# Sampling attention: keys and values prepared two blocks ahead in four buffers, spreads issued before shifts, biases as three bfloat16 rows

## The diff under test

Keys and values are projected, copied, subtracted, split and shifted for block b + 2 instead of b + 1, into four buffers instead of two, with two semaphores for the shifts instead of one. SyncE issues the five spreads of block b + 2 before the shift. GpSimd weighs first and then turns in and splits. TensorE sums the context in two halves, at octs 3 and 5 instead of 1, projects out at oct 8 instead of 3, and turns the cell rows at oct 1 instead of 5; ScalarE's copies and VectorE's update move to match, and the rows are placed one block earlier. In four places (ffn0, a1_off, a1_kv, a1_out; the first attention stays as it was) the bias matmul is bfloat16: three ones rows times three bfloat16 parts of the bias, which GpSimd forms once, in the first stage.

```diff
@@ stage_attention0, pool @@
+        for b in range(GB):
+            prepare(0, b)
+        own = core.const["part_rows"]
+        nc.gpsimd.tensor_copy(part[0], core.bias_all).then_inc(split, 1)
...
+        nc.gpsimd.tensor_tensor(core.all_parts, part[0], part[2], ALU.add).then_inc(core.parts_set, 1)
+        with p.Fori(1, G) as g:
@@ stage_fourier_ffn, pe (the same in a1_off, a1_kv and a1_out) @@
-                    ins = nc.tensor.matmul(out, core.ones_row, core.bias["ffn0"], start=False, stop=True)
+                    ins = nc.tensor.matmul(out, core.three_rows, core.bias_parts["ffn0"], start=False, stop=True)
@@ stage_attention1 @@
-    kvs = [arena.take(3 * GT, BF16) for _ in range(2)]
+    kvs = [arena.take(3 * GT, BF16) for _ in range(GB)]
...
-    kvx = core.counter("a1_kvx", 32 * GB)
+    kvx = [core.counter(f"a1_kvx{i}", 16 * GB) for i in range(2)]
@@ pool @@
         def sample_weights(g, b):
             p.wait_ge(pwd.sem, pwd.at(g, b + 1))
+            p.wait_ge(vpd.sem, vpd.at(g, b))
...
         def step(g, b):
-            if more(g, b + 2):
-                turn_in(g, b + 2)
-            if more(g, b + 1):
-                split_kv(g, b + 1)
             if b and more(g, b - 1):
                 sample_weights(g, b - 1)
                 weigh_values(g, b - 1)
+            if more(g, b + 3):
+                turn_in(g, b + 3)
+            if more(g, b + 2):
+                split_kv(g, b + 2)
@@ sp @@
         def step(g, b):
-            if more(g, b + 1):
-                shift_kv(g, b + 1)
             if more(g, b + 2):
                 spread_places(g, b + 2)
+                shift_kv(g, b + 2)
@@ pe @@
             for m in range(OCTS):
                 sample(g, b * OCTS + m)
-                if m == 1 and more(g, b + 1):
-                    project_kv(g, b + 1)
-                if m == 1 and b >= 2:
-                    sum_ctx(g, b - 2)
-                if m == 3 and b >= 2:
+                if m == 1 and more(g, b + 2):
+                    project_kv(g, b + 2)
+                if m in (3, 5) and b >= 2:
+                    sum_ctx(g, b - 2, (m - 3) // 2)
+                if m == 8 and b >= 2:
                     project_out(g, b - 2)
...
-                if m == 5 and more(g, b + 2):
+                if m == 1 and more(g, b + 2):
                     turn_rows(g, b + 2)
@@ act @@
-            a.wait_ge(gat.sem, gat.at(g, (b - 1) * OCTS))
+            a.wait_ge(gat.sem, gat.at(g, (b - 3) * OCTS))
...
             if b and more(g, b - 1):
                 copy_values(g, b - 1, NK - 1)
-            if b >= 2:
-                copy_ctx(g, b - 2)
-            if b and more(g, b - 1):
                 exps(g, b - 1)
...
-            if more(g, b + 1):
-                high_part(g, b + 1)
+            if more(g, b + 2):
+                copy_rows(g, b + 2)
+                high_part(g, b + 2)
             copy_values(g, b, 0)
             copy_values(g, b, 1)
...
             copy_values(g, b, 2)
+            if b >= 2:
+                copy_ctx(g, b - 2)
@@ dve @@
             key_products(g, b, 0)
+            if more(g, b + 2):
+                rest_part(g, b + 2)
             if more(g, b + 1):
-                rest_part(g, b + 1)
                 onehot(g, b + 1, 0)
             if b:
                 weights(g, b - 1, c)
-            if b % GB == 2 and more(g, b + 2):
-                place_rows(g, b + 2)
-            if b >= 2:
-                update(g, b - 2)
...
                 if k == 3 and b % GB == 1 and more(g, b + 3):
                     cells(g, b + 3, c)
+                    place_rows(g, b + 3)
+            if b >= 2:
+                update(g, b - 2)
```

More of the change, by code:

```diff
@@ L282, in stage_attention0 @@
     aoT = arena.take(P)
+    N = sum(BIAS_ROWS.values())
+    left = arena.take(N)
+    part = [arena.take(N, BF16) for _ in range(3)]
+    split = core.sem("a0_split")
     w_in = core.sem("a0_w_in")
@@ L326, in prepare @@
                 .then_inc(ct.sem, 1)
-        with p.Fori(0, G) as g:
+        for b in range(GB):
+            prepare(0, b)
+        own = core.const["part_rows"]
+        nc.gpsimd.tensor_copy(part[0], core.bias_all).then_inc(split, 1)
+        p.wait_ge(split, 1)
+        nc.gpsimd.tensor_tensor(left, core.bias_all, part[0], ALU.subtract).then_inc(split, 1)
+        p.wait_ge(split, 2)
+        nc.gpsimd.tensor_copy(part[1], left).then_inc(split, 1)
+        p.wait_ge(split, 3)
+        nc.gpsimd.tensor_tensor(part[2], left, part[1], ALU.subtract).then_inc(split, 1)
+        p.wait_ge(split, 4)
+        for i in range(3):
+            nc.gpsimd.tensor_tensor(part[i], part[i], own[:, i:i + 1].to_broadcast([P, N]), ALU.mult).then_inc(split, 1)
+        p.wait_ge(split, 7)
+        nc.gpsimd.tensor_tensor(part[0], part[0], part[1], ALU.add).then_inc(split, 1)
+        p.wait_ge(split, 8)
+        nc.gpsimd.tensor_tensor(core.all_parts, part[0], part[2], ALU.add).then_inc(core.parts_set, 1)
+        with p.Fori(1, G) as g:
             for b in range(GB):
@@ L581, in pe @@
         fns["pe"](t)
+        t.wait_ge(core.parts_set, 1)
         t.wait_ge(w_in, 16)
@@ L715, in parts @@
     def parts(b):
-        return kvs[b % 2].rearrange("p (s i n) -> p s i n", s=3, i=2)
+        return kvs[b % GB].rearrange("p (s i n) -> p s i n", s=3, i=2)
     def load(s):
@@ L767, in step @@
                 weigh_values(g, b - 1)
+            if more(g, b + 3):
+                turn_in(g, b + 3)
+            if more(g, b + 2):
+                split_kv(g, b + 2)
         turn_in(0, 0)
         turn_in(0, 1)
+        turn_in(0, 2)
         split_kv(0, 0)
+        split_kv(0, 1)
         step(0, 0)
@@ L776, in sp @@
     def sp(s):
-        s.wait_ge(kzero, 2)
+        s.wait_ge(kzero, GB)
         def shift_kv(g, b):
             s.wait_ge(kvl.sem, kvl.at(g, 2 * (b + 1)))
-            s.dma_start(parts(b)[0:MOST, :, 1], parts(b)[1:MOST + 1, :, 0]).then_inc(kvx.sem, 16)
-            s.dma_start(parts(b)[MOST:P - 1, :, 1], parts(b)[MOST + 1:P, :, 0]).then_inc(kvx.sem, 16)
+            s.dma_start(parts(b)[0:MOST, :, 1], parts(b)[1:MOST + 1, :, 0]).then_inc(kvx[b % 2].sem, 16)
+            s.dma_start(parts(b)[MOST:P - 1, :, 1], parts(b)[MOST + 1:P, :, 0]).then_inc(kvx[b % 2].sem, 16)
         def spread_places(g, b):
@@ L794, in step @@
         def step(g, b):
-            if more(g, b + 1):
-                shift_kv(g, b + 1)
             if more(g, b + 2):
                 spread_places(g, b + 2)
+                shift_kv(g, b + 2)
         shift_kv(0, 0)
         spread_places(0, 0)
+        shift_kv(0, 1)
         spread_places(0, 1)
@@ L825, in offsets @@
                 nc.tensor.matmul(out, qpT[:, i * P:(i + 1) * P], woff, start=True, stop=False)
-                ins = nc.tensor.matmul(out, core.ones_row, core.bias["a1_off"], start=False, stop=True)
+                ins = nc.tensor.matmul(out, core.three_rows, core.bias_parts["a1_off"], start=False, stop=True)
             ins.then_inc(off.sem, 1)
@@ L840, in project_kv @@
             nc.tensor.matmul(out, cT[:, at:at + P], wkv, start=True, stop=False)
-            nc.tensor.matmul(out, core.ones_row, core.bias["a1_kv"], start=False, stop=True).then_inc(kvp.sem, 1)
+            nc.tensor.matmul(out, core.three_rows, core.bias_parts["a1_kv"], start=False, stop=True).then_inc(kvp.sem, 1)
         def turn_rows(g, b):
@@ L853, in sample @@
             if m == 0:
-                t.wait_ge(kvx.sem, kvx.at(g, 32 * (b + 1)))
+                t.wait_ge(kvx[b % 2].sem, kvx[b % 2].at(g, 32 * (b // 2 + 1)))
             if m % 2 == 0:
@@ L857, in sample @@
                 t.wait_ge(hot.sem, hot.at(g, c + 1))
-            k5 = kvs[b % 2].rearrange("p (s i k e) -> p s i k e", s=3, i=2, k=2)
+            k5 = kvs[b % GB].rearrange("p (s i k e) -> p s i k e", s=3, i=2, k=2)
             for j in range(8):
@@ L866, in sample, with sum_ctx @@
             ins.then_inc(gat.sem, 1)
[L868 to L872, removed]
+        def sum_ctx(g, b, half):
+            if half == 0:
+                t.wait_ge(vpd.sem, vpd.at(g, b + 1))
+                t.wait_ge(cxc.sem, cxc.at(g, b))
+                t.wait_ge(xd.sem, xd.at(g, b))
+            for r in range(half * NK, (half + 1) * NK):
                 ins = nc.tensor.matmul(bank[7][:, 0:P], pv[:, r * P:(r + 1) * P], core.ident,
                                        start=r == 0, stop=r == 2 * NK - 1)
-            ins.then_inc(cxt.sem, 1)
+            if half == 1:
+                ins.then_inc(cxt.sem, 1)
         def project_out(g, b):
@@ L879, in project_out @@
             nc.tensor.matmul(bank[7][:, P:2 * P], cxT, wo, start=True, stop=False)
-            nc.tensor.matmul(bank[7][:, P:2 * P], core.ones_row, core.bias["a1_out"], start=False, stop=True) \
+            nc.tensor.matmul(bank[7][:, P:2 * P], core.three_rows, core.bias_parts["a1_out"], start=False, stop=True) \
                 .then_inc(yd.sem, 1)
@@ L884, in step @@
             if not more(g, b):
-                sum_ctx(g, b - 2)
```

(30 more changed lines are left out.)

## What the kernel has to compute

```python
x = x + L0_xattn(ln(x), ctx, ctx);  x = x + L0_ffn(ln(x))     # ffn: fft, sparse weights, ifft, + bias
x = x + L1_xattn(ctx, ctx, ln(x), mask)                       # the sampling attention
x = x + L1_ffn(ln(x));  x = x + L2_xattn(...);  x = x + L2_ffn(...);  x = x + L3_xattn(...);  x = x + L3_ffn(...)

# L1_xattn, per batch (32), 16 heads of 8, NK = 5 samples per query and head
K = k @ Wk.T + bk;  V = v @ Wv.T + bv;  Qp = q @ Wq.T + bq
off = Qp @ Woff.T + boff
loc_x = mod(ref + off + loc, sign_lens)            # ref = -3 .. 1
ix = ((loc_x / (key_len - 1) * 2 - 1 + 1) * key_len - 1) / 2
x0 = floor(ix);  dx = ix - x0
sk = 0.5 * ((1 - dx) * gather0(Kh, x0) + dx * gather0(Kh, x0 + 1))   # rows out of range are zero
sv = 0.5 * ((1 - dx) * gather0(Vh, x0) + dx * gather0(Vh, x0 + 1))
attn = softmax(einsum(Qh / sqrt(8), sk))           # over the 5 samples
out = (einsum(attn, sv) @ Wo.T) + bo
```

## Where the time went without the edit

| | |
|---|---|
| time, median of 3 (lowest, highest) | 2923.21 us (2913.49, 2930.59) |
| the profiled execution's own time | 2911.52 us |
| its span | 2909.7 us |
| busy in the span: PE, PEld | 1996.3 us (69%), 1611.6 us (55%) |
| DVE | 1587.1 us (55%) |
| ACT | 926.5 us (32%) |
| POOL | 1172.3 us (40%) |
| mean granted TensorE clock | 0.814 of full speed |
| first and last sampling matmul (L863) | 405.2, 862.1 us |
| first and last bias matmul of the Fourier stage (L598) | 342.9, 363.3 us |

### Profiler output for the unedited kernel

One profiled execution on the slowest core, in us unless ns is written; L12 is line 12 of the kernel. 1 busy time (PEld: TensorE's weight loads), 2 busy tenths in 40 slices (PEclk: granted clock), 3 DMA queues, 4 the chain that ended last, 5 costly groups with the idle time before them and its releaser, 6 DMA issues.

```text
span 2909.7 us, 67644 instructions
## 1 busy us (share of the span) xinstructions
PE 1996.3 (69%) x21992; PEld 1611.6 (55%) x21993; DVE 1587.1 (55%) x4478; ACT 926.5 (32%) x2717; POOL 1172.3 (40%) x1231
## 2 busy tenths in 40 slices
PE   3999857887882795599999964955333275877760
PEld 2666647787772464377777753643222144766650
DVE  3666569999975334655555554445565651222225
ACT  2333212221222242356666621312222113444430
POOL 1000123333335444222222223221677763777771
PEclk9999868888885898599999975985555578898985
DMA  2000035665543122000000031112111333333326
GB/s 84 1 0 1 6 124 194 199 210 194 190 158 127 48 72 85 16 1 0 0 0 0 0 134 49 34 43 83 44 49 49 89 95 87 104 96 97 98 54 260
DMA packets 149020, 231.02 MB, mean 79 GB/s; under 512 B 32815, under 2 KB 109163, under 8 KB 147243
## 3 DMA queue, kind: packets, MB, share of 16 engines
q1 hardware_dynamic: 123747, 181.87, 19.8%
q0 software_dynamic: 25088, 46.59, 4.8%
HBM read 172.82 MB, written 60.02 MB: 80 GB/s over the span
## 4 chain that ended last, share of the span: by engine, by line
PE 39%; issue 19%; DVE 14%; POOL 14%; ACT 6%; DMA 4%; SPq 2%; DVEq 1%; POOLq 0%; ACTq 0%
POOL m_sorted_x L1985 8%; POOL m_y L2008 4%; ACT scratch L1435 3%; PE psum L2138 3%; PE psum L1324 2%; PE psum L2132 2%; PE psum L432 2%; PE psum L2158 2%; PE psum L1333 2%; PE psum L1349 2%; PE psum L453 2%; PE psum L1377 2%; PE psum L863 2%; DVE scratch L2477 2%; DVE scratch L1055 1%
## 5 line engine op out<-in xcount | busy, mean ns | idle before, releaser
L1985 POOL DMA_INDIRECT m_sorted_x<-scratch x352 | 342.7, 973 | 128.5 <-issue 103.7
L2454 DVE COPY scratch<-psum 88x512 f32<-88x512 f32 (+2 forms) x156 | 107.3, 688 | 419.6 <-PE psum L2145 414.1
L2008 POOL DMA_INDIRECT m_y<-xnT,scratch x224 | 220.2, 983 | 220.2 <-ACT xnT L2250 142.7
L863 PE MATMUL psum<-scratch 128*128 128x32 bf16 x7680 | 218.6, 179 | 69.7 <-issue 34.2
L1220 POOL TENSOR_TENSOR scratch<-scratch 128x1024 f32<-128x1024 f32 x64 | 121.4, 1897 | 351.9 <-DVE scratch L1268 351.9
L863 PEld LDWEIGHTS psum<-scratch 128*128 128x128 bf16 x7680 | 214.1, 97 | 79.9 <-issue 70.0
L2138 PE MATMUL psum<-scratch,xnT 128*128 x784 | 187.6, 384 | 89.1 <-issue 60.9
L2008 POOL DMA_INDIRECT m_y<-scratch x200 | 196.6, 983 | 95.8 <-issue 47.9
L1435 ACT ACTIVATE scratch<-psum,scratch 128x128 f32<-128x128 f32 x512 | 179.7, 376 | 136.1 <-DVE scratch L1261 136.1
L2138 PEld LDWEIGHTS psum<-scratch,xnT 128*128 128x128 f32 x784 | 134.8, 209 | 116.6 <-issue 106.6
L2158 PE MATMUL psum<-scratch 88*128 (+2 forms) x1248 | 174.2, 284 | 26.7 <-DVE scratch L2454 9.3
(11 more groups left out here) (334 smaller groups left out, 4901.3 us busy)
## 6 DMA issues: line engine op xcount, KB each, us to landing
scratch<-a_places SPq DMA_DIRECT2D x160, 512.0 KB, 6.4
scratch<-m_sorted_x SPq DMA_DIRECT2D x432, 65.0 KB, 1.8
scratch<-m_y SPq DMA_DIRECT2D x16, 1024.0 KB, 5.6
scratch<-in_m_up SPq DMA_DIRECT2D x1, 5808.0 KB
m_sorted_x<-scratch POOLq DMA_INDIRECT x352
m_sorted_x<-in_m_pad SPq DMA_DIRECT2D x83, 65.0 KB, 2.5
scratch<-scratch SPq DMA_DIRECT2D x32, 168.0 KB, 2.6
scratch<-in_ctx SPq DMA_DIRECT2D x2, 2048.0 KB, 12.0
```

What stands on the lines that cost most here:

```text
L863: ins = nc.tensor.matmul(sampled[c % 4][:, h * 4 * DH:(h + 1) * 4 * DH], hots[b % 2][:, at:at + P], k5[:, s, :, :, h * DH:(h + 1) * DH], s ...
L1985: nc.gpsimd.indirect_dma_start(out=sorted_x, out_offset=bass.IndirectOffsetOnAxis(ap=index[i][:, n:n + 1], axis=0), in_=staged[i][:, n * R ...
L2008: nc.gpsimd.indirect_dma_start(out=y_rows, out_offset=bass.IndirectOffsetOnAxis(ap=y_index[q][:, i:i + 1], axis=0), in_=ys[q % RING][:, i ...
L2454: nc.vector.tensor_copy(hTs[u % 2][0:rows], bank[6 + u % 2][0:rows, :]).then_inc(hc.sem, 1)
```

## A guess before measuring

VectorE was taken to set the pace in the sampling attention, busy 52.23 of 57 us. Gains of 18.7 and 5 us less costs of 2 and 6 us gave about 16 us: 2907 us, range 2886 to 2930.

## Measured

New time over old: 1.0058, so slower.

The changed kernel takes 2937.49 us (median of 7 runs, 2934.31 to 2944.51), the kernel before 2922.26 us in the same comparison: 1.0058 times as long, 95% interval 1.0046 to 1.0071. It is slower by 15 to 17 us (15.2 us between the medians), and 2907 us had been predicted. The profiled execution has a span of 2933.1 us, against 2909.7.

A forecast was written before the change was run, and what follows sets the result against it.

The forecast's parts named there:

- TensorE had slack: Sampling attention: TensorE works 46.56 of 57 us against VectorE's 52.23, so most of the bias work there counts nothing.
- Preparing two blocks ahead takes that wait away: Sampling loop: VectorE's rest-part subtraction no longer waits for ScalarE's copy of keys and values, minus 18.7 us over 30 blocks.
- TensorE's wait for the shifted rows: Sampling attention: TensorE's 27.4 us of waits for shifted rows go, but VectorE hides them, so they count nothing.
- The cheaper biases: Fourier stage and ahead of the first block: bfloat16 bias matmuls gain an estimated 5 us; in the loop, nothing.
- The two extra zeroed buffers: Ahead of the loop: two more zeroed buffers and a second block prepared give back 2 us.
- Contention with GpSimd: Sampling loop: GpSimd's splits, now beside one-hots 2 to 4, cost 0.2 us a block, 6 us in all.
- The other side: Sampling loop: splits hold up one-hots, 13 us; with the opening's cost about 2937 us; chance of slower 0.12.

## Review

### Why the prediction was wrong

**What was forecast.** 2907 us, faster, from a gain of 18.7 us by a vanished wait, 5 us by cheaper biases off the loop, less 2 us for more buffers and 6 us for contention with GpSimd. Measured were 2937.49 us, 1.0058 times the kernel before.

**The main cause: the context order, which the prediction gave no cost at all.** The change sums the context at octs 3 and 5, projects it at oct 8, and lets ScalarE copy it behind the sampled values of piece 2. That copy waits for VectorE, so TensorE waits for VectorE in mid block: 51.4 us in all, up to 7.9 us at once. It is then late at the end of its loop, where it also has gaps of 3.1 to 3.7 and 2.3 to 2.6 us, and VectorE's key products wait for sampled pieces, 19.0 us over the stage where there had been 2.4. With ScalarE's copy alone moved one place earlier in the changed kernel, it took 2925.90 us instead of 2937.49. With this order alone put into the kernel before, that kernel took 2934.22 us instead of 2917.96. (There the gap at the loop's start was 5.5 to 6.1 us and one step in four bore all of the loss, so the likeness to the changed kernel's 15 to 17 us is in part luck.) The prediction held that TensorE had slack, 46.56 us busy of 57. That was true of its busy time, but slack in busy time is lost once an engine is made to wait in order for the engine that it feeds.

**"Preparing two blocks ahead takes that wait away": it did not.** This was the prediction's one large gain, 18.7 us. VectorE's wait for ScalarE's copy of the key/value projection was 18.7 us and is 20.0 us. The projection, the copy and the subtraction all moved to block b + 2 together and kept their places within the step. ScalarE still copies behind its exponentials, which wait for VectorE's scores of the block before; TensorE's projection had been ready before that. So the wait was mostly not one for a block that came too late. Only the split and the shift behind the subtraction gained a block: TensorE's wait for the shifted rows fell from 27.4 to 1.8 us, and as forecast it bought nothing that shows. The price of the wait was right: in the changed kernel with the context copied earlier and the bias parts formed later, VectorE's subtraction was put after the first one-hot, the wait fell from 14.1 to 0.3 us and the kernel from 2922.44 to 2908.95 us.

**The cheaper biases.** The prediction counted nothing for them in the loop, and about 5 us ahead of it. The key/value bias fell from two passes of 523 ns to one of 322. The Fourier stage, from first to last bias matmul, went from 20.2 to 18.7 us, so 1.5 us and not most of 5: the row it was worked out from was of another shape, and TensorE's waits for VectorE's updates of x grew from 1.2 to 2.7 us there. In the changed kernel's loop they do count, because TensorE is late there: with the biases back in float32 the sampling stretch was 480.0 us instead of 473.1.

**What the biases cost ahead of the loop was not counted.** The change puts nine GpSimd passes over 856 columns into the first stage. They run beside the first layernorm, whose normalising instructions went from 348 to 683 ns. The first attention's last update of x started at 331.8 us, and at 331.5 with ScalarE's copy moved. Three traced kernels without the passes had it at 322.4 (the kernel before), 323.9 (the changed one with float32 biases) and 327.0 us (the kernel before with the context order changed, whose first stage is the same code). So the passes cost 4.5 to 9.4 us there, and single traces can't say it closer. With the passes moved behind the first layernorm the update started at 328.3 us, and the time was 2935.42 us, no clear gain.

**The two extra zeroed buffers** were put at 2 us together with the second block prepared ahead of the loop. From the last bias matmul of the Fourier stage to the first sampling matmul it took 3.6 us more than before. GpSimd's memsets and the normalising behind them started 5.5 us apart instead of 3.2 (373.0 to 378.6 us, against 364.9 to 368.1), so 2.3 us of it are the buffers; the term was right in kind and 1.6 us short.

**Contention with GpSimd, 6 us forecast on the one-hots, 0.2 us a block.** The mean of the one-hots fell, 957 ns instead of 1060 in the middle of the loop, but that is a mean over fewer that meet a weighing. The mechanism is there. With the copy of the context moved earlier, two one-hots beside the splits take 2.06 us together instead of 1.41, and the block's second one-hot 0.91 instead of 1.09: some 0.5 us in the steps that have it, more than the 0.2 counted. In the long step two instructions of the place computation run beside the splits and take 0.78 and 0.81 us instead of 0.49 (weighing L780, splits L763 and L765, places L1049 to L1052):

```profile
626.13 2.52 POOL L780 TENSOR_TENSOR scratch<-scratch 128x1280 f32<-128x1280 f32 x1 [0.22 <-ACT scratch L976]
626.38 2.62 DVE L1049 SCALAR_TENSOR_TENSOR scratch<-scratch 128x320 f32<-128x320 f32 x1
...
629.11 0.88 POOL L763 TENSOR_TENSOR scratch<-scratch 128x256 bf16<-128x256 f32 x1
629.56 0.78 DVE L1051 SCALAR_TENSOR_TENSOR scratch<-scratch 128x320 f32<-128x320 f32 x1
630.08 0.77 POOL L765 TENSOR_TENSOR scratch<-scratch 128x256 bf16<-128x256 f32 x1
630.38 0.81 DVE L1052 TENSOR_TENSOR scratch<-scratch 128x320 f32<-128x320 f32 x1
```

With that copy moved the sampling stretch is still 464.1 us against 456.9, and the steps that are longer are these, 18.5 for 17.6 and 16.3 for 15.6 us. In the kernel before with the context order changed, where the splits kept their old place, the second of the two took 15.4 to 16.1 us. That the splits make up the remaining 7 us is argued from these rows; no run put them back to their old place with the rest of the change kept. The Trainium skill, SBUF — State Buffer, section "Who interferes with whom", calls the port pair that VectorE and GpSimd share an exclusive lock, so that one instruction blocks the other in full. The trace agrees: in both kernels one VectorE instruction of the place computation runs beside a weighing of 2.5 us and takes 2.62 us, and another of the same kind and shape takes 0.49 us in the kernel before while GpSimd is idle.

**The other side.** The prediction named 2937 us as the strongest way to be slower, which is the measured time, but by splits holding up one-hots and costing 13 us over the loop. The time agrees by luck, and the mechanism was not the main one: with the splits where they are, one copy moved on ScalarE took 11.6 us away.

### What to carry to other kernels

When work is moved to a later slot of an engine that runs in order, follow its inputs through the engines that also run in order. Here ScalarE's copy stood behind a copy that waits for VectorE, the engine that sets the pace, and so TensorE, which feeds VectorE, had to wait for it too; slack in busy time doesn't pay for that. Preparing one item further ahead removes waits only across the boundary that moved; for a wait inside the group that moved, look at what the producer's engine does just before it, and put other work between producer and consumer. A one-off preparation on an "idle" engine has to be looked at beside what the others do in just that moment.

### What the runs showed of the hardware

TensorE has gaps at the start of each round of its long loop, waiting for nothing that the profile shows: 3.1 to 3.7 us before the first 21 sampling matmuls and 2.3 to 2.6 us after them in the changed kernel, and 2.3 to 2.8 us behind the wait for the shifted rows in the kernel before. The first of them is longer elsewhere: 5.4 to 6.9 us with ScalarE's copy of the context moved earlier, and 5.5 to 6.1 us in the kernel before with the context order changed. They cost nothing while TensorE is early. The Trainium skill, Runtime: NRT & Kernel Launch, section "Instruction fetch mechanics", says that a taken branch to a target outside the fetched window makes the engine fetch it first; that would fit their place. No run here shows what the gaps are, nor why their length differs.

The same first stage took 322.4 and 327.0 us to its last update in two profiled executions (the kernel before, and that kernel with the context order changed), so single traces place the moments of the opening only within some us.
